# Six inverse square roots of a two-layer transformer block, taken by GpSimd as a power

**Profiler page.** The page is one execution under the profiler, slowest core; times in us unless marked ns, Lnnn a source line. Parts: engine busy times, 40 slices in busy tenths (PEclk is TensorE's granted clock), DMA queues, the critical chain, the costliest instruction groups (busy, mean ns, idle before and its releaser), DMA issues.

```text
span 247.1 us, 2971 instructions; the slowest of 8 cores (242.5 to 247.1 us)
## 1 busy us (share of the span) xinstructions
PE 195.1 (79%) x894; PEld 130.5 (53%) x894; DVE 155.8 (63%) x436; ACT 127.9 (52%) x266; POOL 117.8 (48%) x112
## 2 busy tenths in 40 slices
PE   0084572899899969787787899677599999999992
PEld 0062340676677844353554566444386777676660
DVE  3279998277546529494897775786476646555541
ACT  2038600079869544786985886730045544535340
POOL 1009990003997760020977897910004755554541
PEclk9999999569999988999999999999759999999997
DMA  4999993000000000000000000000000000000001
GB/s 85 213 279 332 311 328 145 3 0 0 1 0 3 0 3 0 0 0 0 3 1 0 0 4 0 3 0 0 0 1 3 0 0 0 0 4 0 0 0 42
DMA packets 5327, 10.89 MB, mean 44 GB/s; under 512 B 1070, under 2 KB 2606, under 8 KB 5294
## 3 DMA queue, kind: packets, MB, share of 16 engines
q1 hardware_dynamic: 5264, 10.55, 14.0%
q0 software_dynamic: 48, 0.17, 0.4%
HBM read 10.45 MB, written 0.26 MB: 43 GB/s over the span
## 4 chain that ended last, share of the span: by engine, by line
PE 49%; DVE 24%; ACT 12%; issue 6%; POOL 3%; DMA 2%; SPq 2%; POOLq 1%; DVEq 0%; ACTq 0%
PE bank L601 24%; PE bank L610 8%; DVE sc L1243 4%; ACT sc L920 3%; PE bank L637 3%; DMA pad<-in_pad 2%; PE bank L727 2%; PE bank L696 2%; SPq L419 2%; PE bank L659 2%; PE bank L667 2%; PE bank L711 1%; DVE sm L1088 1%; ACT act_t L840 1%; DVE xn L1019 1%
## 5 line engine op out<-in xcount | busy, mean ns | idle before, releaser
L455 POOL TENSOR_TENSOR h_lo<-h,h_hi 128x512 fp32r<-128x512 f32 (+1 forms) x40 | 51.5, 1292 | 75.0 <-ACT h_hi L849 75.0
L1168 DVE TENSOR_TENSOR h<-act_t,bank 128x512 f32<-128x512 f32 (+1 forms) x38 | 26.2, 688 | 33.5 <-ACT act_t L840 32.8
L442 POOL TENSOR_TENSOR w_lo<-w_raw,w_hi 128x384 fp32r<-128x384 f32 (+2 forms) x32 | 38.9, 1237 | 16.7 <-ACT w_hi L780 16.7
L840 ACT ACTIVATE act_t<-bank 128x512 f32<-128x512 f32 (+1 forms) x40 | 23.9, 597 | 36.1 <-PE bank L601 36.0
L601 PE MATMUL bank<-xs_hi,w_hi 128*128 128x512 f32 (+1 forms) x80 | 36.4, 454 | 1.3 <-ACT xs_hi L852 1.3
L601 PE MATMUL bank<-xs_hi,w_lo 128*128 128x512 f32 (+1 forms) x80 | 33.9, 424 | 0.0
L601 PE MATMUL bank<-xs_lo,w_hi 128*128 128x512 f32 (+1 forms) x80 | 33.7, 427 | 0.0
L463 POOL TENSOR_TENSOR sc<-sc,small 128x320 f32<-128x320 f32 x32 | 22.4, 723 | 14.4 <-DVE small L1254 13.8
L1179 DVE TENSOR_TENSOR h<-h,bank 128x512 f32<-128x512 f32 (+1 forms) x38 | 25.8, 687 | 3.3
L849 ACT CAST h_hi<-h 128x512 fp32r<-128x512 f32 (+1 forms) x40 | 24.1, 613 | 3.4 <-DVE h L1168 2.2
L920 ACT ACTIVATE sc<-sc,small,rqb 128x320 f32<-128x320 f32 x32 | 20.7, 647 | 8.6 <-DVE small L1247 8.6
(11 more groups left out here) (203 smaller groups left out, 321.8 us busy)
## 6 DMA issues: line engine op xcount, KB each, us to landing
w_raw<-in_w SPq DMA_DIRECT2D x7, 576.0 KB, 16.3
w_raw<-in_w SPq DMA_DIRECT2D x8, 384.0 KB, 9.7
wa_raw<-in_wa SPq DMA_DIRECT2D x2, 384.0 KB, 11.7
w_raw<-in_w SPq DMA_DIRECT2D x1, 573.0 KB, 18.5
wA<-in_wA SPq DMA_DIRECT2D x1, 384.0 KB, 5.3
rows<-in_rows SPq DMA_DIRECT2D x1, 264.0 KB, 4.4
x_res<-in_x SPq DMA_DIRECT2D x2, 128.0 KB, 4.1
wo<-in_wo SPq DMA_DIRECT2D x1, 256.0 KB, 11.1
```

Of the source, the lines that this page charges most:

```text
L442: return pool.tensor_tensor(lo[:, at:at + width], raw[:, at:at + width], hi[:, at:at + width].bitcast(F32), ALU.subtract)
L455: pool.tensor_tensor(h_lo[0:w, u % HS_BUFS, :], h32[0:w, u % H_BUFS, :], h_hi[0:w, u % HS_BUFS, :].bitcast(F32), ALU.subtract).then_inc(S. ...
L840: act.activation(act_t[0:w, u % 2, :], bank[A_BANKS[u % 2]][0:w, :], ACT.Silu).then_inc(S.silu, 1)
L1168: ins_ = dve.tensor_tensor(h, a, b, ALU.mult)
```

**Timings so far.**

| what | before |
|---|---|
| median of 3 runs | 248.52 us (247.36 to 249.99) |
| the profiled execution: its time / span of the slowest core | 248.92 us / 247.1 us |
| busy: PE, VectorE (DVE), ScalarE (ACT), GpSimd (POOL) | 195.1, 155.8, 127.9, 117.8 us |
| the chain that ended last, by engine | PE 49%, DVE 24%, ACT 12%, issue 6%, POOL 3% |
| first product of TensorE (it waits for the last small DMA) | 12.35 us |
| transposes at the entry of the first feed-forward, the second attention, the second feed-forward | 43.76, 97.34, 175.51 us |

**Computes.**

```python
x = x + tanh(g_xattn[0]) * attention0(layernorm(x), ctx)        # 16 heads of 8, causal
x = x + tanh(g_ffn[0])   * experts0(layernorm(x))               # 4 experts of 512, top 2
x = x + tanh(g_xattn[1]) * attention1(ctx, layernorm(x))        # 8 heads of 64
x = x + tanh(g_ffn[1])   * experts1(layernorm(x))               # 8 experts of 341, top 4, and a shared one

def layernorm(x):            # over the last axis, 128 wide
    return (x - mean(x)) / sqrt(var(x) + 1e-5)

def attention1(x, latents):
    x, latents = layer_norm(x, w_x, b_x), layer_norm(latents, w_l, b_l)
    q = latents @ Wq
    k, v = split(concat([x, latents]) @ Wkv)
    q, k = l2norm(q) * q_scale, l2norm(k) * k_scale     # l2norm: t / max(sqrt(sum(t * t)), 1e-12), per head
    out = softmax(masked(8 * q @ k.T)) @ v
    return layer_norm(out @ Wo, w_o, b_o)
```

**Modification.** VectorE gives the variances (or the sums of squares) to GpSimd by a semaphore. GpSimd adds the epsilon (or takes the maximum with 1e-24), raises the result to the power -0.5 against a column of -0.5, and signals VectorE, which waits before it uses the roots. This is done for: the rows before the first attention (3 columns), those at the entry of the first feed-forward (2), of the second attention (4), of the second feed-forward (2), the first group of query and key norms (40), and the output norm of the last batch (2). Four calls of the Newton helper stay: the even tiles in the first attention, the second group of query and key norms (32), the output norm of the first batch, and the rows of that batch that follow it. The diff, without two hunks that declare semaphores:

```diff
@@ -230,7 +230,7 @@
         rs = sb("rs", [P, 3, TILES])
         xn = sb("xn", [P, TILES, P])
         ctx_hi, ctx_lo = (sb(n, [P, CTX], F32R) for n in ("ctx_hi", "ctx_lo"))
-        warm = sb("warm", [P, 1])
+        warm, minus_half = sb("warm", [P, 1]), sb("minus_half", [P, 1])
 
 
         def split_weights(name, n, scope):
@@ -442,6 +445,17 @@
                 return pool.tensor_tensor(lo[:, at:at + width], raw[:, at:at + width],
                                           hi[:, at:at + width].bitcast(F32), ALU.subtract)
 
+            links = [0]
+
+            def inverse_root(buf, k, v, given, count, made, mul=1.0, add=LN_EPS):
+
+                pool.wait_ge(given, count)
+                to = buf[:, k, 0:v.shape[1]]
+                pool.tensor_scalar(to, v, mul, add, ALU.mult, ALU.add).then_inc(pool_own, 1)
+                links[0] += 1
+                pool.wait_ge(pool_own, links[0])
+                pool.tensor_tensor(to, to, minus_half[:, 0:1].to_broadcast([P, v.shape[1]]), ALU.pow).then_inc(made, 1)
+
             def w1_lo_part(u):
                 pool.wait_ge(w1_hi_made, u + 1)
                 lo_part(w1_raw, w1_hi, w1_lo, L1.at(u), L1.unit_cols(u)).then_inc(w1_lo_made, 1)
@@ -464,19 +478,32 @@
                 ins_.then_inc(c_pn, 1)
 
             pool.dma_start(sel[:, :], ins["sel"]).then_inc(sel_loaded, 16)
+            pool.memset(minus_half[:, :], -0.5).then_inc(pool_own, 1)
+            links[0] += 1
+            pool.wait_ge(pool_own, links[0])
+            inverse_root(rs, 1, mv[:, 1:4, 1], a_var, 1, a_inv)
             for n, piece in enumerate(W0_PIECES):
                 pool.wait_ge(w0_hi_made, n + 1)
                 lo_part(w0_raw, w0_hi, w0_lo, *piece).then_inc(w0_lo_made, 1)
             for n, piece in enumerate(WA_PIECES):
                 pool.wait_ge(wa_hi_made, n + 1)
                 lo_part(wa_raw, wa_hi, wa_lo, *piece).then_inc(wa_lo_made, 1)
+            inverse_root(rs, 1, mv[:, 1::2, 1], a_var2, 1, a_inv2)
             for u in range(L0.units):
                 h_low(L0, u)
                 if u % 2:
                     w1_lo_part(u // 2)
             rest = list(range(W1_IN_L0, L1.units))
 
-            pool.wait_ge(c_rq, 1)
+            inverse_root(rs, 1, mv[:, :, 1], c_var, 1, c_inv, 1.0 + LN_EPS, LN_EPS * LN_EPS)
+            pool.wait_ge(c_ss, 5)
+            pool.tensor_scalar(rqb[:, 0, 0:5 * H1], ss[:, 0:5, :].rearrange("p j h -> p (j h)"), 1e-24, None, ALU.max)\
+                .then_inc(pool_own, 1)
+            links[0] += 1
+            pool.wait_ge(pool_own, links[0])
+            pool.tensor_tensor(rqb[:, 1, 0:5 * H1], rqb[:, 0, 0:5 * H1], minus_half[:, 0:1].to_broadcast([P, 5 * H1]),
+                               ALU.pow).then_inc(c_inv_ss, 1)
+            pool.wait_ge(c_inv_ss, 1)
             keys = kc32[:, :].rearrange("p (h c) -> p h c", h=H1)
             pool.tensor_tensor(keys, keys, rqb[:, 1, 0:H1].unsqueeze(2).to_broadcast([P, H1, C1]), ALU.mult)\
                 .then_inc(c_kcn, 1)
@@ -485,6 +512,8 @@
                     p_normed(m, t)
                 for u in rest[m * len(rest) // SLOTS:(m + 1) * len(rest) // SLOTS]:
                     w1_lo_part(u)
+            inverse_root(rs, 1, c_mv[:, :, 1], c_yvar, 1, c_yinv)
+            inverse_root(rs, 1, mv[:, 2:4, 1], c_var2, 1, c_inv2)
             for u in range(L1.units):
                 h_low(L1, u)
 
@@ -1003,18 +1032,25 @@
             def tile(t):
                 return x[:, t, :]
 
-            def row_stats(tiles):
+            def row_stats(tiles, given=None):
                 for t in tiles:
                     ins_ = dve.bn_stats(stat[:, t, :], tile(t))
                 link(ins_)
                 for t in tiles:
                     ins_ = dve.bn_aggr(mv[:, t, :], stat[:, t, :])
-                link(ins_)
-
-            def rows_in(tiles, mul=1.0, add=LN_EPS):
+                if given is None:
+                    link(ins_)
+                else:
+                    ins_.then_inc(given, 1)
+
+            def rows_in(tiles, made=None):
 
                 some = range(TILES)[tiles]
-                r = rsqrt(mv[:, tiles, 1], len(some), mul, add)
+                if made is None:
+                    r = rsqrt(mv[:, tiles, 1], len(some))
+                else:
+                    dve.wait_ge(made, 1)
+                    r = rs[:, 1, 0:len(some)]
                 for i, t in enumerate(some):
                     ins_ = dve.tensor_scalar(xn[:, t, :], tile(t), mv[:, t, 0:1], r[:, i:i + 1], ALU.subtract, ALU.mult)
                 return ins_
@@ -1036,8 +1072,9 @@
                 link(dve.bn_stats(stat[:, 2, :], ctxr[:, :]))
                 for t in (1, 2, 3):
                     ins_ = dve.bn_aggr(mv[:, t, :], stat[:, t, :])
-                link(ins_)
-                r = rsqrt(mv[:, 1:4, 1], 3, at=1, buf=rs)
+                ins_.then_inc(a_var, 1)
+                dve.wait_ge(a_inv, 1)
+                r = rs[:, 1, 0:3]
                 for b in range(NB):
                     t = 2 * b + 1
                     ins_ = dve.tensor_scalar(xn[:, t, :], tile(t), mv[:, t, 0:1], r[:, t - 1:t], ALU.subtract, ALU.mult)
@@ -1115,7 +1152,7 @@
                 rows_in(slice(0, TILES, 2))
                 dve.wait_ge(a_y, 1)
                 link(a_add(bank[5][:, 0:256], 1))
-                row_stats((1, 3))
+                row_stats((1, 3), a_var2)
 
             def ffn(L):
                 S, E, G, sh = S_OF[L.name], L.E, L.gates, L.shared
@@ -1178,7 +1215,7 @@
                     dve.wait_ge(S.h, u + 1)
                     dve.tensor_tensor(h, h, bank[G_BANKS[p % 2]][0:w, :], ALU.mult).then_inc(S.gated, 1)
 
-                rows_in(slice(1, TILES, 2) if L is L0 else slice(2, TILES)).then_inc(S.rows, 1)
+                rows_in(*((slice(1, TILES, 2), a_inv2) if L is L0 else (slice(2, TILES), c_inv2))).then_inc(S.rows, 1)
                 dve.wait_ge(S.x_hi, 1)
                 dve.tensor_tensor(xs_lo[:, :], bank[X_BANK][:, :], xs_hi[:, :].bitcast(F32), ALU.subtract)\
                    .then_inc(S.x_lo, 1)
@@ -1223,9 +1260,11 @@
             def c_norms(b):
 
                 n0, n1 = (0, 5) if b == 0 else (5, 9)
-                dve.wait_ge(c_ss, 5 if b == 0 else 9)
-                rsqrt(ss[:, n0:n1, :].rearrange("p j h -> p (j h)"), (n1 - n0) * H1, least=1e-24, buf=rqb, at=n0 * H1)
-                dve.engine_nop().then_inc(c_rq, 1)
+                if b == 0:
+                    dve.wait_ge(c_inv_ss, 1)
+                else:
+                    dve.wait_ge(c_ss, 9)
+                    rsqrt(ss[:, n0:n1, :].rearrange("p j h -> p (j h)"), (n1 - n0) * H1, least=1e-24, buf=rqb, at=n0 * H1)
                 dve.wait_ge(c_qk, QK_TILES.index(("p", "k", 2 * b + 1)) + 1)
                 for t in (2 * b, 2 * b + 1):
                     ins_ = scaled(k32[:, t, :], sum_at("k", t))
@@ -1272,7 +1311,11 @@
                 link(ins_)
                 for t in range(2):
                     ins_ = dve.bn_aggr(c_mv[:, t, :], c_stat[:, t, :])
-                link(ins_)
+                if b == 0:
+                    link(ins_)
+                else:
+                    ins_.then_inc(c_yvar, 1)
+                    dve.wait_ge(c_yvar, 1)
                 for t in range(2):
                     ins_ = dve.scalar_tensor_tensor(out=yn[:, t, :], in0=y[:, t * P:(t + 1) * P],
                                                     scalar=c_mv[:, t, 0:1], in1=lno[:, 0, :],
@@ -1280,19 +1323,23 @@
                 ins_.then_inc(c_yd, 1)
 
             def c_add(b):
-                r = rsqrt(c_mv[:, :, 1], 2)
+                if b == 0:
+                    r = rsqrt(c_mv[:, :, 1], 2)
+                else:
+                    dve.wait_ge(c_yinv, 1)
+                    r = rs[:, 1, 0:2]
                 dve.wait_ge(c_yd, b + 1)
                 for t in range(2):
                     ins_ = dve.scalar_tensor_tensor(out=tile(2 * b + t), in0=yn[:, t, :], scalar=r[:, t:t + 1],
                                                     in1=tile(2 * b + t), op0=ALU.mult, op1=ALU.add)
                 link(ins_)
-                row_stats((2 * b, 2 * b + 1))
+                row_stats((2 * b, 2 * b + 1), c_var2 if b else None)
 
             def pass_c():
 
                 dve.wait_ge(S_OF[L0.name].x, NB)
-                row_stats(range(TILES))
-                rows_in(slice(0, TILES), 1.0 + LN_EPS, LN_EPS * LN_EPS).then_inc(c_xn, 1)
+                row_stats(range(TILES), c_var)
+                rows_in(slice(0, TILES), c_inv).then_inc(c_xn, 1)
                 dve.wait_ge(c_csq, 1)
                 c_sum(0, sq[:, 1, :])
                 c_setup_all()
```

More of the change, by code:

```diff
@@ L331, in build @@
         rw_ready, gate_ready, own = sem("rw_ready"), sem("gate_ready"), sem("dve_own")
+        a_var, a_inv, a_var2, a_inv2, c_var, c_inv, c_inv_ss, c_yvar, c_yinv, c_var2, c_inv2, pool_own = (sem(n) for n in (
+            "a_variances", "a_inverses", "a_row_variances", "a_row_inverses", "c_variances", "c_inverses",
```

(5 more changed lines are left out.)

**Estimate beforehand.** Bound where the change acts by a VectorE chain into TensorE's transposes: small sites sum to -2.9 us, 40 wide columns add +1.3, net -1.6, from 248.5 to 246.9 us; 8 in 10 between 244.4 and 251.5.

**After the run.** The kernel now needs 2.0% more time.

The changed kernel took 253.57 us (252.47 to 254.27, 4 runs) beside 248.19 us of the kernel before (247.36 to 249.99, 4 runs): a ratio of 1.0203, interval 1.0134 to 1.0272. It is slower by 5.4 us, where 1.6 us of gain were forecast; the range given ended at 251.5. The profiled execution has a span of 251.6 us on its slowest core, which is again core 5.

A forecast was written before the change was run, and what follows sets the result against it.

The forecast's parts named there:

- Where it acts, and the links: Where the change acts, a VectorE chain into TensorE's transposes binds; nine Newton steps take 1.78 us, bound by links, not data.
- First norms: Rows before the first attention: the change is hidden, since the first projections wait for a DMA until 12.35 us.
- The small sites' cost: Each small site costs 0.85 us (multiply-add 0.35, power guessed 0.5) and frees 0.9; first feed-forward entry -0.9, all on path.
- Entry of the second attention: TensorE's filler runs until 97.19 us and the transposes start at 97.34 anyway, so about -0.2 us.
- Entry of the second feed-forward: Two sites give -2.4 us on VectorE, but TensorE had only been idle for 1.82 us, so -1.8.
- the wide power: 40 query and key norm columns: some 80 ns each, 3.2 us, with crossings 3.6 against 2.1, +1.3 on the path.
- The rival that the prediction named: Power element by element in software: 0.25 us a column, wide norms +8, net +6, 254 us; slower by over 1%: 0.28.

**Why the prediction was wrong.**

The main cause is one instruction. GpSimd takes 159 ns a column for a power, so the 40 columns of query and key norms take 6.76 us on the path, where VectorE's nine Newton steps had taken 2.1 us in all. With these 40 columns given back to VectorE and the five small powers left on GpSimd, the kernel took 243.94 us beside 248.83 before, a gain of 2.0%; with all six as powers, 253.57 beside 248.19, a loss of 2.0%. The same instruction with a subtraction in place of the power took 0.25 us and the kernel 244.55: what costs is the operation, not the hand-over. A second cause follows from the first: after the long wait that the power makes, TensorE ran for a time at half its clock. With filler products in that wait the changed kernel took 4.1 us less (249.16 instead of 253.23).

Step by step:

- **Where it acts, and the links.** "The steps are bound by their links": right. Nine steps took 1.78 us on two columns and 2.1 us on forty, so VectorE pays nearly the same for any width. GpSimd does not.
- **First norms.** "Hidden": right. TensorE's first product, which waits for a DMA, came at 11.1 us on average over the cores, before and after.
- **The small sites' cost.** The prediction set 0.85 us a site. At the entry of the first feed-forward it is 1.1 us from the last variance to the normed rows, against 1.8 before, and from TensorE's first product to the transposes there it is 0.7 us less on most cores (31.4 to 30.7), against 0.9 forecast. The two-column power took 0.70 us, where 0.5 was guessed. A small miss.
- **Entry of the second attention.** "About -0.2", as TensorE's filler runs on until its transposes anyway: right in kind on six of eight cores. On the slowest core the rows were written by 93.56 us (92.45 + 1.11), while TensorE was in its filler, and the transposes started at 94.96; on two others the transposes still waited 0.73 us for the rows. From the transposes of the first feed-forward to these it was 53.4 us on average before and 52.8 and 53.3 in two profiled executions of the changed kernel; single cores vary from 51.6 to 53.8, so 0.2 cannot be told from nothing.
- **Entry of the second feed-forward.** "-1.8", as VectorE's 2.4 us were capped by TensorE's idle time: right in size. From the first scores of the second attention to these transposes it was 63.6 us on most cores before, and 61.7 to 62.0 with the 40 columns given back to VectorE, so 1.6 to 1.9 less. But VectorE's chain gave 1.9 us and not 2.4: TensorE's weight load waited 2.65 us for the rows before and 0.71 after. That this is near the cap is luck.
- **The step that failed: the wide power, "some 80 ns per column", 3.2 us, "+1.3 on the path".** It is 159 ns a column and 6.76 us, 7.2 with the hand-over. (By the prediction's own terms, 3.6 against 2.1, the step is +1.5.) From the transposes at the entry of the second attention to its first scores the time grew by 6.0 us on each core, from 14.5 to 20.5. Of this 5.1 us is the longer chain (7.2 against 2.1), and it stays when TensorE's clock is kept up; 0.9 is the clock. Twice the price a column gave over three times the loss, because only what goes beyond the old 2.1 us counts. The rival that the prediction named, a power at 0.25 us a column, had the sign right and the cost per column as its mechanism; whether the power is worked out in software no run shows. That its 254 us is so near to 253.57 is luck: its price is 1.6 times the measured one, and it had no term for the clock. No row of the kernel before had a power in it, and the term that decided the sign was a guess. The Trainium skill (GPSIMD Engine Reference, section 3.1) counts about 2.6 cycles per element for a two-input elementwise instruction, by an estimate 2.2 ns a column at the 1.2 GHz of its example. The trace agrees for subtractions, 2.4 ns a column between widths of 384 and 768; the power, at 159, lies far outside it.
- **What was left out: TensorE's clock.** The long wait was priced at its own length. After TensorE's 5.74 us of idle time its granted clock was 0.50 on the slowest core for the next 18 us. With six filler products in that wait, the granted clock there was 1.00 on seven of eight cores in every stretch from 112 to 136 us (0.95 and 0.77 in two stretches of the other), and the kernel took 249.16 us instead of 253.23 on the same chip, as much as the kernel before (249.19): 4.1 us less, of which 0.9 lies before the first scores. On six of the eight cores of the changed kernel the clock was back by 118 us, and the two on which it was not were the slowest. The Trainium skill (TensorE: Matmul & The Clock Gate, Part 1) describes the low clock as the default state, which activity releases; the traces agree, since products that nobody reads were enough to keep the clock at 1.00.

The books, by ratios to the kernel before: five small powers -2.0% (0.9797, -4.9 us); the wide power's wait, with the clock kept up by filler, +2.0% (from 0.9797 to 0.9999, +5.0 us); the lower clock after the wait +1.5 to +2.0% (from 0.9999 to 1.0148 and 1.0203, the two times that the changed kernel was measured, +3.7 to +5.1 us). As each step runs from one measured kernel to the next, they add up by construction, and that is no test. The other order is a test: the kernel before with only the wide power on GpSimd took 255.92 us beside 248.83, 7.1 more, which with -4.9 would give +2.2, where +5.4 and +4.0 were measured. In the profiled spans averaged over the cores the two parts do add (+7.5 - 3.7 = 3.8, against 3.4 and 4.6 measured). But the time is that of the slowest core, and how much clock each core loses differs: from the first scores to the transposes of the second feed-forward it took from 62.0 to 66.2 us on the cores of one execution. How the difference comes about is not shown further.

**What to carry to other kernels.**

Before handing a small chain to GpSimd, ask how wide it is. The VectorE chain was nearly flat in width (1.8 us on two columns, 2.1 on forty), GpSimd's power cost 0.38 us plus 0.16 us a column; an estimate from this kernel's rows (hand-over of about 0.4 us and that line, against 1.8 us) puts the break-even near six columns. Of the kernels measured here the fastest gives GpSimd the roots of two to four columns and leaves the 40 to VectorE: 243.94 us. Where a term has no row and decides the sign, the range must cover the rival in full. And price an added wait of TensorE at its length plus what the granted clock loses behind it: here 5.0 us and 3.7 to 5.1 us, and filler products took the second part away.

**What the runs showed that was not expected.**

The small powers gave more than they took off the path. With the 40 columns on VectorE and the five small powers on GpSimd the time fell by 4.9 us, where the two sites on the path gave about 2.6. The profiled executions show where more came from. On the slowest cores (span 247.1 us before, 242.1 then) the way to the first feed-forward was shorter by 0.7 us, the stretch from the first scores of the second attention to the transposes of the second feed-forward by 1.7, and the last stage, from there to the end, by 2.1 (71.6 to 69.5); 0.4 is that TensorE's first product came earlier, which is chance. Averaged over the cores the gain is smaller, 3.7 us, with 0.7 of it in the last stage (70.24 to 69.57). In the kernel before, TensorE had stood idle for 1.82 us ahead of the last stage, and in the 6.5 us from 175.51, where that stage begins on core 5, the granted clock of some cores was low:

```profile
core 3: us, PE busy (x) PEld busy (x) DVE busy (x) ACT busy (x) POOL busy (x), PEclk, DMA share, GB/s
175.51:182.00 6.49, 5.79 (x22) 4.89 (x23) 2.88 (x9) 2.03 (x3) 0.00 (x0) 0.68 0.00 0
...
core 4: us, PE busy (x) PEld busy (x) DVE busy (x) ACT busy (x) POOL busy (x), PEclk, DMA share, GB/s
175.51:182.00 6.49, 6.49 (x20) 5.30 (x20) 3.42 (x12) 2.11 (x3) 0.00 (x0) 0.50 0.00 0
...
core 5: us, PE busy (x) PEld busy (x) DVE busy (x) ACT busy (x) POOL busy (x), PEclk, DMA share, GB/s
175.51:182.00 6.49, 5.81 (x20) 4.90 (x21) 2.12 (x7) 1.22 (x3) 0.00 (x0) 0.55 0.00 0
```

Core 6 had 0.50 as well, and the other four 1.00. The last stage took 70.4 to 71.6 us on these four cores and 69.5 to 69.9 on the others. With the wide power alone on GpSimd, which keeps this wait, six of eight cores had 0.66 or 0.67 in the 10 us there (180 to 190 us), and the stage took 70.7 us on average. In the profiled execution with only the small powers on GpSimd, where TensorE's idle time ahead of the stage is gone, all eight cores had 1.00:

```profile
core 5: us, PE busy (x) PEld busy (x) DVE busy (x) ACT busy (x) POOL busy (x), PEclk, DMA share, GB/s
172.60:180.00 7.40, 5.55 (x28) 4.12 (x26) 4.78 (x18) 3.19 (x5) 0.00 (x0) 1.00 0.00 0
```

So a wait of 1.8 us went with a lowered clock behind it on 10 of 16 cores of two profiled executions. In the five profiled executions of kernels with the small powers, where TensorE's row shows no idle time there, the clock was 1.00 in the first 6.5 us of the last stage on all 40 cores. That the shorter wait is what kept the clock up here was not tried by itself, as it was for the long wait.
